# Attention scores: sixteen float32r products of high and low halves in place of four float32 products

## What was changed

q and k are written by ScalarE as float32r (the high half, `q_h` and part 0 of `k_rep`). VectorE then computes the low halves from the same PSUM banks, as value plus bias minus the high half. The scores become four rounds of four products, one round for each of high-high, low-high, high-low and low-low, each round on the four row groups, accumulated in PSUM. The spread of k carries both halves and waits for the low one.

```diff
-        q_parts = sb("q_parts", [P, P])
-        k_rep = [sb(f"k_rep{p}", [P, N]) for p in range(2)]
+        q_h, q_l = sb("q_h", [P, P], F32R), sb("q_l", [P, P], F32R)
+        k_rep = [sb(f"k_rep{p}", [P, 2, N], F32R) for p in range(2)]
...
             def spread_k(a):
-                sp.wait_ge(k_saved, count(a, GROUPS, GROUPS))
+                sp.wait_ge(kl_saved, count(a, GROUPS, GROUPS))
                 k = k_rep[a.parity]
                 for g in range(1, GROUPS):
-                    sp.dma_start(k[g * D:(g + 1) * D, :], k[0:D, :]).then_inc(k_spread[a.parity], 16)
+                    sp.dma_start(k[g * D:(g + 1) * D].bitcast(F32), k[0:D].bitcast(F32)).then_inc(k_spread[a.parity], 16)
...
 # VectorE, finish(a, b)
                 save_out(b, 0)
+                save_q_low(a)
                 if is_at_most(b, B - 3):
                     split_x_high(b.plus(2))
+                    save_k_low(b.plus(2))
+
+            def save_q_low(a):
+                dve.wait_ge(q_saved, count(a, 1, 1))
+                nc.vector.scalar_tensor_tensor(q_l[:], q_ps[:, 0:P], vec[:, COL_BQ:COL_BQ + 1], q_h[:].bitcast(F32),
+                                               ALU.add, ALU.subtract).then_inc(ql_saved, 1)
+
+            def save_k_low(a):
+                for g in range(GROUPS):
+                    rows, cols = slice(g * D, (g + 1) * D), slice(g * P, (g + 1) * P)
+                    dve.wait_ge(k_saved, count(a, GROUPS, g + 1))
+                    nc.vector.scalar_tensor_tensor(k_rep[a.parity][0:D, 1, cols], k_bank(a)[rows, 0:P],
+                                                   vec[rows, COL_BK:COL_BK + 1],
+                                                   k_rep[a.parity][0:D, 0, cols].bitcast(F32),
+                                                   ALU.add, ALU.subtract).then_inc(kl_saved, 1)
 # VectorE, first slot
                     split_x_high(a.plus(1))
+                    save_k_low(a)
                     for c in range(CK):
                         save_x1(a, c)
                     save_pgv(a.plus(1), 2)
                     save_pgv(a.plus(1), 3)
+                    save_q_low(a)
+                    save_k_low(a.plus(1))
 # TensorE, project_pgv(a, j)
                 if j == 1 and is_at_least(a, 1):
-                    pe.wait_ge(k_saved, count(a, GROUPS, GROUPS))
+                    pe.wait_ge(kl_saved, count(a, GROUPS, GROUPS))
 # TensorE, scores(b)
-                pe.wait_ge(q_saved, count(b, 1, 1))
+                pe.wait_ge(ql_saved, count(b, 1, 1))
                 pe.wait_ge(k_spread[b.parity], (b.pair + 1) * (16 * (GROUPS - 1)))
-                for j in range(NT):
-                    rows = slice(j * D, (j + 1) * D)
-                    nc.tensor.matmul(s_ps[j][:], q_parts[rows, :], k_rep[b.parity][rows, :], start=True, stop=True,
-                                     tile_position=(j * D, 0)).then_inc(s_ready, 1)
+                products = ((q_h, 0), (q_l, 0), (q_h, 1), (q_l, 1))
+                for n, (q, part) in enumerate(products):
+                    for j in range(NT):
+                        rows = slice(j * D, (j + 1) * D)
+                        done = nc.tensor.matmul(s_ps[j][:], q[rows, :], k_rep[b.parity][rows, part, :], start=(n == 0),
+                                                stop=(n == 3), tile_position=(j * D, 0))
+                        if n == 3:
+                            done.then_inc(s_ready, 1)
```

More of the change, by code:

```diff
@@ L170, in xattn_kernel @@
         k_spread = [sem(f"k_spread{p}") for p in range(2)]
+        kl_saved, ql_saved = sem("kl_saved"), sem("ql_saved")
         bn_steps, std_ready = sem("bn_steps"), sem("std_ready")
@@ L328, in save_k @@
                     rows = slice(g * D, (g + 1) * D)
-                    nc.scalar.activation(k_rep[a.parity][0:D, g * P:(g + 1) * P], k_bank(a)[rows, 0:P], ACT.Identity,
+                    nc.scalar.activation(k_rep[a.parity][0:D, 0, g * P:(g + 1) * P], k_bank(a)[rows, 0:P], ACT.Identity,
                                          bias=vec[rows, COL_BK:COL_BK + 1]).then_inc(k_saved, 1)
@@ L367, in save_q @@
                 act.wait_ge(q_ready, count(a, 1, 1))
-                nc.scalar.activation(q_parts[:], q_ps[:, 0:P], ACT.Identity,
+                nc.scalar.activation(q_h[:], q_ps[:, 0:P], ACT.Identity,
                                      bias=vec[:, COL_BQ:COL_BQ + 1]).then_inc(q_saved, 1)
```

## The program it belongs to

```python
# layer 0 (per batch): theta, phi, g are 1x1 projections of x, ctx, ctx
W = einsum('bnc,bcm->bnm', theta_x, phi_x) / N
y = einsum('bnm,bmc->bnc', W, g_x).transpose(0, 2, 1)
x1 = bn_gamma * (w_w @ y + w_b - bn_mean) * rsqrt(bn_var + 1e-5) + bn_beta + x
# layer 1, D = 32
q = einsum('bcn,dc->bnd', x1, Wq) + bq
k = einsum('bcn,dc->bdn', ctx, Wk) + bk[:, None]
v = einsum('bcn,dc->bdn', ctx, Wv) + bv[:, None]
attn = softmax(einsum('bnd,bdm->bnm', q, k), axis=2)
out = einsum('bcm,bnm->bcn', v, attn) + x1
```

## Baseline

| | before |
|---|---|
| median of three runs | 332.42 us |
| the profiled execution's own time | 332.09 us |
| span of its profile | 330.3 us |
| PE busy | 321.1 us (97%) |
| DVE busy | 230.6 us (70%) |
| ACT busy | 170.0 us (51%) |
| POOL busy | 74.7 us (23%) |
| granted TensorE clock | 1.0 of full speed |

### Profiler output for the unedited kernel

How to read it: one execution, slowest core, us unless ns; L and a number is a source line. 1 busy time by engine, 2 the same in 40 slices (tenths; PEclk the granted TensorE clock), 3 DMA queues, 4 the chain that set the end, 5 groups by cost and what they waited for, 6 DMA issues and landing times.

```text
span 330.3 us, 5879 instructions
## 1 busy us (share of the span) xinstructions
PE 321.1 (97%) x2039; PEld 246.2 (75%) x2039; DVE 230.6 (70%) x467; ACT 170.0 (51%) x424; POOL 74.7 (23%) x35
## 2 busy tenths in 40 slices
PE   8878999999999999999999999999999999999996
PEld 4656878687787868778786877868688786877754
DVE  4866867675886767677675767867577676757673
ACT  4567365372636538263562836347273644726350
POOL 0520320405022050502205041230503114050000
PEclk9999999999999999999999999999999999999999
DMA  7314050331505024050511405032150503311011
GB/s 265 117 26 152 21 196 0 91 125 36 180 2 188 26 84 131 32 183 0 152 63 56 159 32 183 0 111 103 47 167 21 193 0 94 121 39 49 2 65 64
DMA packets 16506, 29.51 MB, mean 89 GB/s; under 512 B 2032, under 2 KB 2288, under 8 KB 16496
## 3 DMA queue, kind: packets, MB, share of 16 engines
q1 hardware_dynamic: 16208, 29.30, 26.3%
q10 hardware_dynamic: 288, 0.07, 0.1%
HBM read 17.83 MB, written 8.39 MB: 79 GB/s over the span
## 4 chain that ended last, share of the span: by engine, by line
PE 90%; DVE 4%; DMA 3%; SPq 1%; ACT 1%; issue 0%
PE pv_ps L797 28%; PE ring_ps L653 25%; PE pv_ps L653 12%; PE s_ps L763 8%; PE s_ps L757 5%; PE ring_ps L720 4%; PE ring_ps L667 2%; PE ring_ps L729 2%; PE s_ps L746 2%; DMA pack_b<-w_pack_b_dram 2%; DMA k_rep<-k_rep 1%; DVE wtheta_h L491 1%; DVE negmax L501 1%; PE ring_ps L854 1%; DVE phig L516 1%; DVE v_l L517 1%
## 5 line engine op out<-in xcount | busy, mean ns | idle before, releaser
L278 POOL TENSOR_TENSOR ctx_l<-ctx_sb,ctx_h 128x1024 fp32r<-128x1024 f32 x15 | 36.0, 2401 | 197.7 <-DVE ctx_h L431 195.6
L339 ACT ACTIVATE probs<-s_ps,negmax 128x512 f32<-128x512 f32 x64 | 43.8, 695 | 41.8 <-DVE negmax L501 41.8
L797 PE MATMUL pv_ps<-pt_h,v_l 128*128 128x512 f32 x128 | 55.0, 430 | 0.0
L797 PE MATMUL pv_ps<-pt_h,v_h 128*128 128x512 f32 x128 | 52.1, 407 | 0.4 <-ACT pt_h L350 0.4
L541 DVE SCALAR_TENSOR_TENSOR out_sb<-pv_ps,vec,x 128x512 f32<-128x512 f32 x32 | 24.0, 751 | 39.5 <-PE pv_ps L797 39.5
L797 PE MATMUL pv_ps<-pt_l,v_h 128*128 128x512 f32 x128 | 50.8, 397 | 0.0
L501 DVE TENSOR_REDUCE negmax<-s_ps 128x1 f32<-128x512 f32 x64 | 39.8, 684 | 8.3 <-PE s_ps L757 8.3
L284 POOL TENSOR_TENSOR x_l<-x_sb,x_h 128x1024 fp32r<-128x1024 f32 x16 | 38.5, 2405 | 24.0 <-DVE x_h L437 15.0
L547 DVE TENSOR_TENSOR pt_l<-s_ps,pt_h 128x512 fp32r<-128x512 f32 x62 | 38.4, 679 | 0.5 <-ACT pt_h L350 0.5
L368 ACT ACTIVATE q_parts<-s_ps,vec 128x128 f32<-128x128 f32 x16 | 5.9, 368 | 62.4 <-PE s_ps L746 62.4
L350 ACT CAST pt_h<-s_ps 128x512 fp32r<-128x512 f32 x62 | 31.7, 602 | 0.2 <-PE s_ps L763 0.2
(11 more groups left out here) (103 smaller groups left out, 563.0 us busy)
## 6 DMA issues: line engine op xcount, KB each, us to landing
x_sb<-x_dram SPq DMA_DIRECT2D x16, 512.0 KB, 4.4
out_dram<-out_sb SPq DMA_DIRECT2D x32, 256.0 KB, 2.1
ctx_sb<-ctx_dram SPq DMA_DIRECT2D x15, 512.0 KB, 3.6
k_rep<-k_rep SPq DMA_DIRECT2D x48, 64.0 KB, 2.0
ctx_sb<-ctx_dram SPq DMA_DIRECT2D x2, 256.0 KB, 3.3
pgv_raw<-w_pgv_dram SPq DMA_DIRECT2D x2, 256.0 KB, 3.6
pack_b<-w_pack_b_dram SPq DMA_DIRECT2D x1, 256.0 KB, 5.8
pack_a<-w_pack_a_dram SPq DMA_DIRECT2D x1, 192.0 KB, 5.7
```

The costliest lines, as they stand in the source:

```text
L278: nc.gpsimd.tensor_tensor(ctx_l[b.parity][:], ctx_sb[b.parity][:], ctx_h[b.parity][:].bitcast(F32), ALU.subtract).then_inc(ctx_l_done, 1)
L339: nc.scalar.activation(probs[:, j, :], s_ps[j][:], ACT.Exp, bias=negmax[:, j:j + 1], accum_out=rowsum[:, j:j + 1]).then_inc(exp_done, 1)
L797: last = nc.tensor.matmul(pv_ps[c][:], v[p][:, i, c * P:(c + 1) * P], pt[:, i, :], start=(step == 0), stop=(step == 3 * NT - 1))
```

## Timing with the edit

The kernel now needs 1.4% more time.

The changed kernel takes 336.63 us (median of four executions, 336.16 to 337.5) against 332.24 us before: 1.0139 times the time before, 95% interval 1.0111 to 1.0166. It is 4.4 us slower.

A forecast was written before the change was run, and what follows sets the result against it. The prediction took TensorE to bound the kernel, busy 321.1 of 330.3 us. It summed 332.4 + 1.0 (start) + 0.6 (q's low half) - 0.8 (rounds) = 333.2 us, range 330.6 to 336.6.

The forecast's parts named there:

- the rounds: Scores of each batch: sixteen float32r products in four rounds take 1.02 us instead of 1.07, -0.8 us in all.
- the wait at the start: First batch's scores: the k spread follows four subtractions and carries twice the bytes, not hidden, +1.0 us.
- the low half of q: Two scores that wait for q from ScalarE: the low half adds about 0.3 us each time, +0.6 us.
- The loop hides VectorE's work and the spread: Loop batches: 1.25 us of subtractions fall where VectorE idles 2.65 us; they and the doubled spread are hidden.
- The far side: Slower case, score rounds: weight reloads stall each round 0.05 us or more, +2.4 us and up; non-overlapping groups cost far more.

## Review

### Why the prediction failed

The forecast was 333.2 us, 0.8 us slower, with a range up to 336.6; measured were 336.63 us, 4.4 us slower. The direction was right, the size was off by a factor of five. Of the three terms of the sum one had the wrong sign (the rounds), one was half of what it should have been (the wait at the start) and one twice (the low half of q), and a fourth, the clock, was missing.

**The main cause.** The loss is made mostly once, at the start. The first batch's k must be copied by DMA to three more row groups of TensorE (the k spread) before its scores can start, and this is the one spread that TensorE waits for. The change puts four subtractions of VectorE ahead of it and doubles its bytes. TensorE reached its first scores 3.92 us after the q projection instead of 2.01, and in all ten executions of the changed kernel the mean granted clock was 0.995 or less: in the first one profiled it was at half from about 25.7 to 32.5 us, which stretched the first slot (from the first batch's scores to the second's) from 18.21 to 19.74 us. Together that is 3.4 of 4.7 us, counted from the first q projection to the end. In a second trace of the same kernel it is 1.80 and 0.43 us of 3.4 us. With only the first spread put back to what it was (the high half alone, not waiting for VectorE), the kernel took 333.22 us where the change on the same chip took 335.93 us: 2.7 of the 3.7 us lost there were gone. Some 0.5 us of this is more than the undoing, as the first scores then came 1.49 us behind the q projection and not 2.01; that leaves an estimate of 2.2 us for the first spread.

**Start: predicted +1.0 us, measured +1.91 us and a term that was missing.** The prediction saw this path, four subtractions behind the split of x and twice the bytes, and under-sized it. Relative to the q projection the spread was issued 1.14 us later, since the last subtraction ended 1.1 us behind ScalarE's last write of k; this alone is the whole predicted term. The last transfer took 4.11 us to land, not 3.33, which is the other 0.78 us. How much of that the doubled bytes make is less sure: the third transfer took 3.87 to 4.13 us in four traces with 128 KB, and with 64 KB 3.33 and 3.61 us in two traces but 2.0 to 2.1 us in two others, one with the spread issued later and one with the first spread of the change put back. With the spread as before and only the sixteen float32r products new, the first scores came 2.31 us behind the q projection, so of the 1.91 us some 0.3 us may be scatter. The estimate of 0.25 us for a small VectorE operation was also low: 0.34 us for the 32x128 ones and 0.35 us for the 128x128 one.

**The clock: not in the sum at all.** The page of before showed TensorE at full clock in all slices, and the prediction took that as given and put nothing down for it. But the clock fell where TensorE had stood idle. The kernel before, with nothing added but a wait that held the first scores to 2.98 us behind the q projection, had it at half from about 26 to 29.5 us. The changed kernel with 13 dummy products in the gap kept it at 1.00 in its trace, with a first slot of 18.29 us. Over all executions the low mean clock goes with the length of the unfilled gap, and not with the float32r rounds:

| kernel | first scores behind the q projection, us | rounds | executions with a mean clock of 0.995 or less |
|---|---|---|---|
| change, first spread put back | 1.49 | yes | 1 of 12 |
| before | 2.01 | no | 10 of 23, and 5 of 17 on another chip |
| before, with the sixteen rounds | 2.31 | yes | 3 of 10 |
| before, with a later spread | 2.98 | no | 10 of 10 |
| change, gap filled with dummy products | 3.69 | yes | 2 of 6 |
| change, with float32 scores | 3.91 | no | 5 of 6 |
| change | 3.92 and 3.81 | yes | 10 of 10 |

The gap is that of the one trace of each; where the clock fell in the executions without a trace is not known. What varies too is how long it stays low and so what it costs: in the trace of the change 1.53 us, in a second trace of it (at half from 27.7 to 31.1 us) 0.43 us, and in one execution of the kernel with the same gap of 3.91 us and float32 scores nothing. Why equal gaps end differently stays open. The Trainium skill, on the page "TensorE: Matmul & The Clock Gate", section "What's actually happening", describes a gate with half and full rate that watches how busy TensorE has been. The two levels in these traces, 0.50 and 1.00, agree with it, and so do the falls: inside the idle spell in one trace (25.7 us, the first product at 26.16) and 0.7 us behind it in two others.

**The rounds: predicted -0.8 us, measured +0.9 us.** The guess was that the stretch of the scores in each batch would shrink from 1.07 to 1.02 us, four rounds of 0.23 us and 0.1 us for the tiles. It grew to 1.13 us in every loop batch, and 13 batches took 254.37 instead of 253.50 us. The rounds do run at one per 0.23 us, as was argued from the 512-column products. What was wrong was the price of entering and leaving the narrow tiles: the first round took 0.34 us and the last one 0.33, each 0.1 us over 0.23, so that the tiles cost 0.21 us and not 0.1, and four rounds are 1.13 us. (The 0.32 us from the last wide product to the first score is the same as before.) With the rounds alone in the old kernel the time was 333.31 us, 1.0029 times the kernel before (1.0001 to 1.0057). The Trainium skill's page "TensorE: Matmul & The Clock Gate", section "Measured speedup vs the span model", gives four row tiles (contraction 32, 512 columns) as measured at 3.07 times the speed. In this case a round of four starts every 0.23 us inside the stretch, as one wide product does, so there they pack closer to four times; the measurement decides. By the whole stretch, 1.13 us for four rounds, it is 3.3 times, an estimate that counts each product at 0.23 us when alone.

**q's low half: predicted +0.6 us, measured +0.3 us.** Two scores wait for q, the first batch's and the last's, and 0.3 us was put down for each. The last paid 0.28 us: from the fifteenth scores to it 17.24 us with low halves and float32 scores, 16.96 before. At the first the k spread covers it.

**The loop hides VectorE's work and the spread: right.** With the low halves, their waits and the doubled bytes but float32 scores, a loop batch took exactly the old 19.50 us. VectorE's 25.8 us more of busy time, at 77% of the span, did not lengthen the loop.

**The far side.** The prediction put the danger in stalls from reloading weights within a row group, 0.05 us or more a round. There are none to see at 0.23 us a round. Its upper bound was close to the measured time for a reason that does not hold.

### What to carry to other kernels

When work is added to a path that the loop hides by a whole slot, look at the first pass, where that slot does not exist; size it from the chain in the trace, transfer included. Treat an idle spell of the matrix engine as possibly more expensive than its length, since the clock may fall in it or shortly behind it: spells of 2.35 to 3.3 us did this here in nearly every execution. Watch the mean clock of several executions, as one profile can show either outcome. Four rounds of float32r products on row groups took 1.13 us here where the four float32 products that they replace took 1.07, so splitting the operands in all four combinations gave no time on TensorE.

### What the runs showed of the hardware

- The clock fell to half even behind a short wait: 2.35 us of idle TensorE in the old kernel with a later spread, at 0.50 from about 26 to 29.5 us. The kernel before itself, which idles 1.38 us at this place, had a mean clock of 0.995 or less in 10 of 23 executions on one chip and 5 of 17 on another. On the first chip those ten have a median of 333.3 us and the other thirteen one of 331.6 us, on the second 333.3 and 332.05 us, so a low mean clock goes with 1.2 to 1.7 us more. Where in the run it fell is not known for them, since only one execution of a kernel leaves a trace.
- Sixteen loads and products in tiles of 32 rows issue fast enough: inside the stretch a round of four 32x512 float32r products starts every 0.23 us, as often as one 128x512 product.
- A transfer of the k spread of 128 KB took 2.4 us to land in the median against 2.0 us for 64 KB. The third of the first batch took 3.87 to 4.13 us in four traces with 128 KB; with 64 KB it took 3.33 and 3.61 us in two and 2.0 to 2.1 us in two others, for a reason that stays open.
